# A graph-attention and mixture-of-experts kernel: expert pairs in phases of two, a ring of 16, second halves loaded as 128 rows

## The diff under test

Each TensorE phase now does one kind of work for two pairs (`phase`), with the buffers between the stages made four deep instead of two, and the other engines follow the same order. The ring has 16 slots. The second half of a pair is loaded by a transfer of 128 rows that fills all partitions of the slot; three pairs later, after a wait for it, a transfer of 64 rows overwrites the lower partitions with the first half. Padding written ahead of each expert's rows grows from 64 to 128 rows. Idle matmuls are added before the first transposes.

```diff
-CAP = NPAD + H
+CAP = NPAD + P
 ROW = D + 2
 HALVES = (2 * N_TOK + N_EXP * (H - 1)) // H
 FPAIRS = -(-HALVES // 2)
-RING = 12
+RING = 16
 TURNS = FPAIRS // RING
 REST = FPAIRS - TURNS * RING
+ROWGROUPS = 2
+BEHIND = 3
...
-        xt = p32f[:, 0:2 * P].rearrange("p (s n) -> p s n", s=2)
+        xt = p32f[:, 0:4 * P].rearrange("p (s n) -> p s n", s=4)
         combt = plo[0:N_EXP, 2:4, :].rearrange("p r n -> p (r n)").bitcast(fp32)
-        hc = p32f[:, 2 * P:6 * P].rearrange("p (s h n) -> p s h n", s=2, h=2)
-        ht = p32f[:, 6 * P:10 * P].rearrange("p (s h n) -> p s h n", s=2, h=2)
-        w1b = [p32f[:, (10 + 2 * s) * P:(12 + 2 * s) * P] for s in range(3)]
-        w1b.append(plo[:, 2:4, :].rearrange("p r n -> p (r n)").bitcast(fp32)[:, 0:HID])
+        hc = p32f[:, 4 * P:8 * P].rearrange("p (s h n) -> p s h n", s=2, h=2)
+        w1b = [p32f[:, (8 + 2 * s) * P:(10 + 2 * s) * P] for s in range(4)]
+        ht = fx_all[:, 2 * FXC + 2 * RING * D:2 * FXC + 2 * RING * D + 16 * P].bitcast(fp32).rearrange("p (s h n) -> p s h n", s=4, h=2)
         w2b = phi[:, :, :].rearrange("p r n -> p (r n)").bitcast(fp32).rearrange("p (s n) -> p s n", s=4)
 
         rings = big[:, 5 * NPAD:]
         xg = rings[:, 0:RING * ROW].rearrange("p (s n) -> p s n", s=RING)
-        ys = rings[:, RING * ROW:RING * (ROW + D)].rearrange("p (s n) -> p s n", s=RING)
+        ys = fx_all[:, 2 * FXC:2 * FXC + 2 * RING * D].bitcast(fp32).rearrange("p (s n) -> p s n", s=RING)
...
-            with eng.Fori(1, TURNS) as it:
+            with eng.Fori(1, TURNS - 1) as it:
                 turn(it, RING)
+            turn(TURNS - 1, RING)
             turn(TURNS, REST)
+
+
+        def exists(it, c):
+            return not isinstance(it, int) or it * RING + c < FPAIRS
...
-            sp.dma_start(xs.rearrange("(e r) d -> r e d", r=CAP)[0:H],
-                         padrow[0:H, None, :].to_broadcast([H, N_EXP, ROW]))\
+            sp.dma_start(xs.rearrange("(e r) d -> r e d", r=CAP)[0:P],
+                         padrow[:, None, :].to_broadcast([P, N_EXP, ROW]))\
...
-            row_regs = entry_registers(sp, "row", 8)
-            rows = load_entries(sp, row_regs, 2 * P, XS_ROWS - H)
+            row_regs = entry_registers(sp, "row", 8 * ROWGROUPS)
+            groups = [None] * ROWGROUPS
+
+            def load_rows(it, c):
+                g = c // 4 % ROWGROUPS
+                groups[g] = load_entries(sp, row_regs[8 * g:8 * g + 8], it * (2 * RING) + (2 * P + 2 * c), XS_ROWS - P)
+
+            def row_of(c, s):
+                return groups[c // 4 % ROWGROUPS][2 * (c % 4) + s]
+
+            load_rows(0, 0)
             for c in range(2):
                 sp.wait_ge(scat_s[c], 64 * (BLOCKS // 2 + (1 - c)))
 
+            def load_second(it, c):
+                wait_scattered(sp, it, c)
+                sp.dma_start(xg[:, c, :], xs[ds(row_of(c, 1), P), :]).then_inc(xb_s[c], 16)
+
+
+            def load_first(it, c):
+                if c < 0:
+                    it, c = it - 1, c + RING
+                sp.wait_ge(xb_s[c], it * 16 + 16)
+                sp.dma_start(xg[0:H, c, :], xs[ds(row_of(c, 0) + H, H), :]).then_inc(xg_s[c], 16)
+
             def load_turn(it, n):
+                if not isinstance(it, int) or it > 0:
+                    groups[ROWGROUPS - 1] = held_entries(sp, row_regs[8 * ROWGROUPS - 8:], XS_ROWS - P)
                 for c in range(n):
                     if c % 4 == 0 and not (isinstance(it, int) and it * RING + c == 0):
-                        rows[:] = load_entries(sp, row_regs, it * (2 * RING) + (2 * P + 2 * c), XS_ROWS - H)
-                    wait_scattered(sp, it, c)
-                    for s in range(2):
-                        sp.dma_start(xg[H * s:H * s + H, c, :], xs[ds(rows[2 * (c % 4) + s], H), :])\
-                          .then_inc(xg_s[c], 16)
+                        load_rows(it, c)
+                    load_second(it, c)
+                    if not (isinstance(it, int) and it * RING + c < BEHIND):
+                        load_first(it, c - BEHIND)
+                if isinstance(it, int) and it == TURNS:
+                    for c in range(n - BEHIND, n):
+                        load_first(it, c)
...
+            stay_awake(*idle, 16)
 
 
             def transpose_pair(it, c):
-                pe.wait_ge(xg_s[c], it * 32 + 32)
+                pe.wait_ge(xg_s[c], it * 16 + 16)
...
+            groups = [load_entries(pe, expert_regs[4 * g:4 * g + 4], 4 * g, N_EXP - 1) for g in range(2)] + [None] * 2
 
             def first_of(c):
-                return groups[c // 4 % 3][c % 4]
-
-            transpose_pair(0, 0)
-            transpose_pair(0, 1)
+                return groups[c // 4 % 4][c % 4]
+
+            def phase(stage, it, c, ahead, *arg):
+                for d in range(ahead, ahead + 2):
+                    if exists(it, c + d):
+                        stage(it + (c + d) // RING, (c + d) % RING, *[a(c + d) for a in arg])
+
+            for c in range(4):
+                transpose_pair(0, c)
+                if c < 3:
+                    stay_awake(*idle, 8)
             pe.wait_ge(b2a_s, 6)
-            hidden(0, 0, first_of(0))
-            transpose_pair(0, 2)
-            transpose_hidden(0, 0)
-            hidden(0, 1, first_of(1))
+            for c in range(2):
+                hidden(0, c, first_of(c))
+            for c in range(4, 6):
+                transpose_pair(0, c)
+            for c in range(2):
+                transpose_hidden(0, c)
+            for c in range(2, 4):
+                hidden(0, c, first_of(c))
 
 
             def pairs_turn(it, n):
-                groups[0] = held_entries(pe, expert_regs[0:4], N_EXP - 1)
-                for c in range(n):
-                    if n == RING or c + 3 < n:
-                        transpose_pair(it + (c + 3) // RING, (c + 3) % RING)
-                    if n == RING or c + 1 < n:
-                        transpose_hidden(it + (c + 1) // RING, (c + 1) % RING)
-                    if n == RING or c + 2 < n:
-                        hidden(it + (c + 2) // RING, (c + 2) % RING, first_of(c + 2))
-                    results(it, c, first_of(c))
-                    if c % 4 == 1 and (n == RING or c + 3 < n):
-                        g = (c + 3) // 4 % 3
-                        groups[g] = load_entries(pe, expert_regs[4 * g:4 * g + 4], it * RING + (c + 3), N_EXP - 1)
+                groups[0:2] = [held_entries(pe, expert_regs[4 * g:4 * g + 4], N_EXP - 1) for g in range(2)]
+                for c in range(0, n, 2):
+                    phase(transpose_pair, it, c, 6)
+                    phase(transpose_hidden, it, c, 2)
+                    phase(hidden, it, c, 4, first_of)
+                    phase(results, it, c, 0, first_of)
+                    if c % 4 == 2 and (exists(it, c + 6)):
+                        g = (c + 6) // 4 % 4
+                        groups[g] = load_entries(pe, expert_regs[4 * g:4 * g + 4], it * RING + (c + 6), N_EXP - 1)
...
-                act.wait_ge(hp_s, it * RING + (c + 1))
-                A(xt[:, c % 2, :], xtp[c % 2][:, 0:P], ACT.Copy).then_inc(xt_s, 1)
+                if not isinstance(it, int) or it * RING + c >= 4:
+                    act.wait_ge(hp_s, it * RING + (c - 1))
+                A(xt[:, c % 4, :], xtp[c % 2][:, 0:P], ACT.Copy).then_inc(xt_s, 1)
...
+                for c in range(0, n, 2):
+                    phase(pair_in, it, c, 6)
+                    phase(pick_w2, it, c, 2, second_of)
+                    if c % 4 == 0 and (exists(it, c + 4)):
+                        entries[:] = load_entries(act, expert_regs, it * RING + (P + c + 4), N_EXP - 1)
+                    phase(copy_hidden, it, c, 4)
+                    phase(result, it, c, 0)
...
+                for c in range(0, n, 2):
+                    for d in (6, 7):
+                        if exists(it, c + d):
+                            pick_w1(it + (c + d) // RING, (c + d) % RING, second_of(c + d))
+                    for d in (2, 3):
+                        if exists(it, c + d):
+                            relu(it + (c + d) // RING, (c + d) % RING, of_pair(c + d))
```

More of the change, by code:

```diff
@@ L65, in gnn_moe_program @@
         x_sb = sb("x_sb", [P, TILES, D], fp32)
-        fx = sb("fx", [P, TILES, FXC], fp16)
+        fx_all = sb("fx", [P, TILES * FXC], fp16)
+        fx = fx_all.rearrange("p (t n) -> p t n", t=TILES)
         w1_sb = sb("w1_sb", [P, N_EXP * W1C], fp32)
@@ L267, in gnn_moe_program @@
         padw_s = sem("padding_written")
+        xb_s = [sem(f"second_half_loaded{c}") for c in range(RING)]
         xg_s = [sem(f"tile_loaded{c}") for c in range(RING)]
@@ L475, in _ @@
             link(pool.iota(padrow[:, D:D + 1].bitcast(i32), [[0, 1]], base=NOWHERE, channel_multiplier=0))
-            link(pool.tensor_scalar(region[:, :], iota_e[:, :], float(CAP), float(H), ALU.mult, ALU.add))
+            link(pool.tensor_scalar(region[:, :], iota_e[:, :], float(CAP), float(P), ALU.mult, ALU.add))
```

(63 more changed lines are left out.)

## What the kernel has to compute

```python
# x: (3327, 128), adj: (3327, 3327)
x = x + gnn(layernorm(x), adj, Wq, Wk)      # cosine-normalised masked softmax attention
x = x + ffn(layernorm(x))                   # 64 experts, the top 2 of each token

def ffn(xf):
    topk_logits, topk_idx = top_k(xf @ Wr + br, 2)
    gates = softmax(topk_logits, axis=1)
    for e in range(64):
        h = relu(xf @ W1[e] + b1[e])        # 128 -> 256
        y = h @ W2[e] + b2[e]               # 256 -> 128
        out = out + combine[:, e:e + 1] * y
```

## The kernel as it stood

| what | value |
|---|---|
| time, median of 3 (lowest to highest) | 513.04 us (512.24 to 514.03) |
| the profiled execution: its time, its span | 511.31 us, 509.5 us |
| busy share PE, DVE, ACT, POOL | 91%, 80%, 65%, 49% |
| first and last gather issued by SyncE (166 of them) | 350.18, 481.3 us |
| first transpose of the expert stage, last result scatter begins | 352.97, 491.26 us |
| granted TensorE clock, 355.6 to 361.7 us, then to 484 us | 0.51, 1.00 |
| waits of SyncE for a scatter to land, 350 to 490 us | 7.3 us in 3 waits |

### One profiled run, no edit

The page is one execution under the profiler, slowest core; times in us unless marked ns, Lnnn a source line. Parts: engine busy times, 40 slices in busy tenths (PEclk is TensorE's granted clock), DMA queues, the critical chain, the costliest instruction groups (busy, mean ns, idle before and its releaser), DMA issues.

```text
span 509.5 us, 17246 instructions
## 1 busy us (share of the span) xinstructions
PE 462.3 (91%) x5409; PEld 386.0 (76%) x5410; DVE 409.9 (80%) x1226; ACT 330.1 (65%) x784; POOL 249.9 (49%) x301
## 2 busy tenths in 40 slices
PE   6766899999999999999999999997998999999940
PEld 5543899999999999999999999975665666666620
DVE  4887669899999999999999998775677777777626
ACT  4786666766666666676666767521687788778730
POOL 6885005355282543726437264342366566666540
PEclk8899999999999999999999999999899999999975
DMA  8900786564836649345272619521222322322119
GB/s 336 244 10 0 290 316 234 225 234 162 344 126 250 211 171 326 141 183 181 118 278 69 219 54 405 190 78 42 58 76 74 75 69 76 79 74 73 39 54 349
DMA packets 30472, 83.20 MB, mean 163 GB/s; under 512 B 6415, under 2 KB 21616, under 8 KB 25700
## 3 DMA queue, kind: packets, MB, share of 16 engines
q1 hardware_dynamic: 25604, 75.63, 43.7%
q0 software_dynamic: 4320, 6.89, 4.1%
q10 hardware_dynamic: 512, 0.23, 0.2%
HBM read 72.01 MB, written 12.74 MB: 166 GB/s over the span
## 4 chain that ended last, share of the span: by engine, by line
PE 45%; SPq 21%; DVE 12%; issue 11%; POOL 5%; DMA 3%; ACT 2%; DVEq 0%; POOLq 0%; ACTq 0%
SPq L412 17%; PE score L646 16%; PE acc L664 6%; PE acc L668 6%; PE acc L666 6%; PE score L643 5%; DVE plo L1095 3%; DVE big L1042 3%; SPq L345 2%; POOL w_sb L485 2%; DMA w_sb<-yt 2%; PE score L587 1%; POOL w_sb L469 1%; DVE w_sb L1070 1%; PE route L684 1%
## 5 line engine op out<-in xcount | busy, mean ns | idle before, releaser
L646 PE MATMUL score<-big 128*128 (+1 forms) x1014 | 157.1, 273 | 0.0
L918 ACT ACTIVATE p<-score 128x512 f32<-128x512 f32 x169 | 101.1, 598 | 73.9 <-PE score L646 55.2
L1095 DVE TENSOR_TENSOR plo<-p,phi 128x512 f16<-128x512 f32 x169 | 120.1, 719 | 13.6 <-ACT phi L919 11.0
L664 PE MATMUL acc<-fx,phi 128*128 128x129 f16 x676 | 124.4, 220 | 2.0 <-DVE plo L1095 2.0
L668 PE MATMUL acc<-fx,plo 128*128 128x129 f16 x676 | 124.8, 222 | 0.0
L666 PE MATMUL acc<-fx,phi 128*128 128x128 f16 x676 | 124.2, 219 | 0.0
L568 POOL DMA_INDIRECT yt<-big x83 | 80.7, 972 | 63.1 <-issue 39.0
L919 ACT ACTIVATE phi<-score 128x512 f16<-128x512 f32 x169 | 100.7, 596 | 0.0
L643 PE MATMUL score<-idm,big 128*128 128x128 bf16 x676 | 92.7, 219 | 0.5 <-DVE big L1042 0.5
L646 PEld LDWEIGHTS score<-big 128*128 128x128 f16 x1014 | 84.8, 98 | 3.9
L534 POOL DMA_INDIRECT xs<-pay,posi x52 | 66.7, 1282 | 26.1 <-DVE posi L1187 14.0
(11 more groups left out here) (163 smaller groups left out, 873.9 us busy)
## 6 DMA issues: line engine op xcount, KB each, us to landing
big<-adj_in SPq DMA_DIRECT2D x26, 1664.0 KB, 7.4
w_sb<-w_in SPq DMA_DIRECT2D x8, 1032.0 KB, 9.6
big<-xs SPq DMA_DIRECT2D x166, 32.5 KB
big<-w_in SPq DMA_DIRECT2D x1, 3328.0 KB
xs<-padrow SPq DMA_DIRECT2D x1, 2080.0 KB, 19.6
w_sb<-yt SPq DMA_DIRECT2D x4, 512.0 KB, 5.0
big<-w_in SPq DMA_DIRECT2D x1, 1664.0 KB
big<-w_in SPq DMA_DIRECT2D x2, 768.0 KB
```

What stands on the lines that cost most here:

```text
L646: last = mm(o, qk[:, a, cols], qk[:, c, ds(b * 256, 256)], start=False, stop=(n == 2 and j == 1), skip_group_check=True)
L664: mm(acc[odd][:, i, 0:D + 1], phi[:, r, w], fx[:, t, D:FXC], start=(t == 0 and i == 0), stop=False, skip_group_check=True)
L918: A(p32[:, r, :], score[r][:, :], ACT.Exp)
L1095: V.tensor_tensor(plo[:, r, :], p32[:, r, :], phi[:, r, :], ALU.subtract).then_inc(lo_s, 1)
```

## Expected

The prediction took SyncE's gather issues to bound the expert stage. From 513.0 us it took 11.2 for shorter issues and 1 for fewer loop turns, added 3.3 for waits and 1 for start and drain: 505 us, range 497 to 517.

## Timing with the edit

The edit cost 1.8% of the run time.

The changed kernel takes 521.86 us (median of 4, 520.87 to 522.18) beside 512.64 us for the kernel before in the same comparison: a ratio of 1.0175, 95% interval 1.0149 to 1.0200. It is slower by about 9.2 us. The profiled execution has a span of 520.4 us against 509.5 us before, 10.9 us more.

A forecast was written before the change was run, and what follows sets the result against it.

The forecast's parts named there:

- SyncE, which issues the gathers, sets the pace: Expert stage: SyncE's issues bound it at 1.57 us a pair, with TensorE close behind at 1.50 us.
- phases of two pairs alone bring little there: Expert stage: phases can take TensorE below 1.50 us a pair, but not below what SyncE delivers.
- the 128-row gather issues in 333 ns, 11.2 us less on SyncE: Second-half gathers on SyncE: 128 rows issue in 333 ns against 468 for 64, saving 83 x 0.135 = 11.2 us.
- The rival in the prediction: SyncE's gathers: 333 ns belongs to the other load's long rows, leaving 517 us; slower by over 0.3% was given 0.23.
- the 3.3 us for one more wait: SyncE in the expert stage: one added wait in each pair, estimated at 0.04 us, costs 3.3 us in all.
- the 1 us for fewer turns of the loop: SyncE's loop in the expert stage: some two fewer turns at 0.4 us each save about 1 us.
- the later start and longer drain cost about 1 us: Expert stage's start and end: first half three pairs behind and four transposes ahead cost about 1 us beyond TensorE's gain.
- the added idle matmuls may hold TensorE's clock: TensorE, first pairs of the expert stage: idle matmuls may hold the clock, off SyncE's path; no size given.

## Looking back

### Why the prediction was wrong

It forecast 505 us (497 to 517) and a faster kernel; the time was 521.9 us beside 512.6, and the kernel is slower. The main cause is the longer drain: from the last gather to the last scatter 17.0 us where it was 10.0, which is 7.0 of the 10.9 us that the profiled execution grew. It stands uncompensated because the forecast gain, a shorter issue of the gathers, did not come.

- **That SyncE, which issues the gathers, sets the pace, and that phases of two pairs alone bring little there: right as to the pace, but the phases alone are a loss.** TensorE became able to do a pair in 1.35 us, formerly 1.50, but with the old loads put back under the new phases the gathers still took 130.8 us from first to last (131.1 before), and the kernel took 516.85 us beside 512.04.
- **That the 128-row gather issues in 333 ns, 11.2 us less on SyncE: this step failed.** The 333 ns were read from a load of the attention stage that never stands behind a 64-row gather. In the alternation of the new kernel the 128-row issue takes 431 ns at the median, the 64-row issue 481 (468 before), the register operations ahead of them 43 and 51 ns (37 before), and a pair takes the same 1.31 us. The rival in the prediction, that the short issue belongs to the long rows of that other load and not to their count, is not right either: with every gather made 128 rows and a ring of 24, each took 333 ns at the median and the kernel, whose sum is then not the reference's, 502.36 us. The shorter issue exists, but not right behind a 64-row gather. With the new loads alone in the old order the gathers took 130.3 us, 0.8 less than before, so the 11.2 us of saving, the 3.3 us for one more wait and the 1 us for fewer turns of the loop came to nearly nothing together.
- **That the later start and longer drain cost about 1 us: wrong in size, and the main cause of the measured outcome.** From the last gather to the last scatter it takes 17.0 us where it took 10.0. A pair is transposed six or seven pairs ahead of the result that TensorE makes in the same round (three before), and its first half comes three pairs behind the second. So 13 scatters start after the last gather was issued, formerly 6 and one in the same moment. GpSimd starts one every 1.28 us at the soonest, so from the first of the 13 to the last it takes 15.4 us at least. The prediction let TensorE make this up; but TensorE waits at SyncE's pace during the stage, and once it waits no more, from 485.8 us, it still has work to about 495.3 us, and six scatters follow, 1.28 us apart. The phases alone lengthen the drain by 5.1 us (to 15.1), the new loads alone by 2.2 us (to 12.2), which adds up to 7.3 us beside the 7.0 of both.
- **The ring of slots between gathers and scatters was left out of the sum.** It grew from 12 to 16 slots, but the loads add three pairs between a slot's first load and its scatter and the phases three or four, more than four slots make good, and SyncE waited for slots 8 times, 3.0 us. With 24 slots the gathers took 130.6 us instead of 133.3, and the kernel 519.02 us. This is most of the part that neither half of the change shows alone: the phases alone cost 0.93%, the loads alone 0.24%, both 1.75%.
- **That the added idle matmuls may hold TensorE's clock, off SyncE's path: right that it is off the path; that they hold it is not shown.** From 356 to 361 us the granted clock was 0.50, that is 1.2 GHz, before, and full after; the gathers were not sooner for it. With a ring of 24 and the same idle matmuls it was full there too, but 0.50 from 366 to 371 us.

What stays open is the 1.7 us ahead of the first gather. The attention stage ended that much later in the profiled execution of after. That profile, and those of both kernels with a ring of 24, show a mean granted clock of 0.93 from 50 to 100 us, the other three 1.00; the larger padding is in all three, but also in the kernel with the new loads alone, which shows 1.00. No run here settles it.

### What to carry to other kernels

Find the pace setter, then count what it will issue beside what: a duration read from one transfer holds for its surroundings, and the cheap check is to make all neighbours alike. Deeper lookahead behind a pace setter buys nothing while the stage runs, and is paid at its end: a first estimate is the number of items in flight times the slowest engine of the drain (here 12 steps of 1.28 us from the first of 13 scatters to the last, 15.4 of the 17.0 us measured). When stages move further apart, let the ring between them grow by as many slots, counted to the landing of the last transfer and not to its issue; here the distance grew by six or seven pairs and the ring by four.

### What the runs showed of the hardware

An issue of a gather of 128 rows on SyncE took 333 ns behind another of 128 rows, but 431 to 438 ns at the median when it alternated with gathers of 64 rows, which took 468 to 481 ns themselves. The cause inside SyncE was not examined. The chain of waits of the changed kernel (410 to 445 us) shows both values for the same line:

```profile
424.68 0.44 SPq L425
...
428.83 0.34 SPq L425
...
439.11 0.34 SPq L425
```

The first stands right behind a gather of 64 rows. The second comes after a load of row numbers, the third after a wait for a slot: with something else, or a pause, ahead of it the issue takes 0.34 us again, as it does behind a neighbour of 128 rows.

The longest issues are another matter. In the expert stages of the six kernels 34 gathers took from 0.9 to 1.7 us to issue. In every one of these cases a transfer of 16 KB on the queue that the profile calls `q8 instruction` had begun 0.05 to 0.71 us earlier. They were four or five in each kernel with 12 or 16 slots, and eight and nine with 24 slots, where the loop over the turns of the ring runs only once and most of its code is written out. That the loading of code holds up the issue is not shown, only that the two go together.
